# Attention with an adjacency mask: the softmax shift by two VectorE operations, the subtraction on GpSimd in halves, and a later adjacency load

## What was changed

`shift_of` was one VectorE operation that read two SBUF tiles (`maxes` and `lifts`, 128x8) with a minimum gathered into `shift`. It becomes a maximum over `maxes` (`top_of`) and a multiply and add on one column (`shift_of`), each with one SBUF tile as its input; the tile `lifts` and its setup go. The subtraction `lower_send` becomes two operations of 1024 columns each; the first stands before the adjacency load in GpSimd's order, the second after it. The load has one more wait: the transpose of the preceding unit, the last one issued, must have landed. On VectorE the first masked chunk of a unit moves ahead of the mask's conversion, and `mean_variance` and `add_eps` move back.

```diff
@@ -282,8 +281,9 @@
                 wait(pool, scores_taken, 2 * CH * (t - 1))
                 pool.dma_start(mask[:, t % 2, :], adj_tiles[:, t, :]).then_inc(first_adj_loaded[t], 16)
 
-            def load_adj(t, part):
-
+            def load_adj(t, part, unit, h, tile):
+
+                wait_apart(pool, sent[h], 16 * (tile + 1))
                 if isinstance(t, int) and t == FIRST_TILES:
                     pool.wait_ge(projected, len(jobs))
                 else:
@@ -297,11 +297,15 @@
                 wait_apart(pool, sent[h], 16 * tile)
                 nc.gpsimd.tensor_copy(d_parts[:, h, 0, :], rows[:, h, SEND_COLS]).then_inc(send_hi_ready, 1)
 
-            def lower_send(unit, h, tile):
-
-                wait_apart(pool, send_hi_ready, unit + 1)
-                nc.gpsimd.tensor_tensor(d_parts[:, h, 1, :], rows[:, h, SEND_COLS], d_parts[:, h, 0, :], ALU.subtract)\
-                  .then_inc(send_lo_ready, 1)
+            def lower_send(unit, h, part):
+
+                if part == 0:
+                    wait_apart(pool, send_hi_ready, unit + 1)
+                c = slice(part * HALF // 2, (part + 1) * HALF // 2)
+                sub = nc.gpsimd.tensor_tensor(d_parts[:, h, 1, c], rows[:, h, SEND_COLS][:, c], d_parts[:, h, 0, c],
+                                              ALU.subtract)
+                if part == 1:
+                    sub.then_inc(send_lo_ready, 1)
 
             def sum_up(tile, par):
 
@@ -340,6 +344,7 @@
             load_first_adj(1)
             upper_send(0, 0, 0)
             lower_send(0, 0, 0)
+            lower_send(0, 0, 1)
 
             def pair(p, last):
                 first = isinstance(p, int) and p == 0
@@ -355,12 +360,13 @@
                             inverse_deviation(tile - 2, r)
                     if not (last and k == 3):
                         upper_send(unit + 1, 1 - h, tile + h)
+                        lower_send(unit + 1, 1 - h, 0)
                     if h == 0 and not (first and r == 0) and not last:
-                        load_adj(tile + 2, 1)
+                        load_adj(tile + 2, 1, unit, h, tile)
                     elif h == 1 and not (last or (isinstance(p, int) and p == PAIRS - 2 and r == 1)):
-                        load_adj(tile + 3, 0)
+                        load_adj(tile + 3, 0, unit, h, tile)
                     if not (last and k == 3):
-                        lower_send(unit + 1, 1 - h, tile + h)
+                        lower_send(unit + 1, 1 - h, 1)
 
             pair(0, False)
             pair(1, False)
@@ -494,12 +500,16 @@
                                                scale=1.0, scalar=2 * MASKED, op0=ALU.add, op1=ALU.max,
                                                accum_out=maxes[:, h, j:j + 1]).then_inc(scores_taken, 1)
 
+            def top_of(unit, h):
+
+                wait_apart(dve, scores_taken, CH * (unit + 1))
+                nc.vector.tensor_reduce(top[:, h:h + 1], maxes[:, h, :], AX.X, ALU.max).then_inc(tops_ready, 1)
+
             def shift_of(unit, h):
 
-                wait_apart(dve, scores_taken, CH * (unit + 1))
-                nc.vector.tensor_tensor_reduce(out=lifted[:, :], in0=maxes[:, h, :], in1=lifts[:, :],
-                                               scale=neg_scale[:, :], scalar=FARTHEST, op0=ALU.add, op1=ALU.min,
-                                               accum_out=shift[:, h:h + 1]).then_inc(shifts_ready, 1)
+                wait_apart(dve, tops_ready, unit + 1)
+                nc.vector.tensor_scalar(shift[:, h:h + 1], top[:, h:h + 1], neg_scale[:, :], LIFT, ALU.mult, ALU.add)\
+                  .then_inc(shifts_ready, 1)
 
             def lower_turn(n, s):
                 dve.wait_ge(hi_ready, n + 1)
@@ -592,8 +599,10 @@
                 else:
                     h, j = divmod(n, CH)
                     mask_max(n, h, 0, 0, j, None)
-                    if n == CH:
+                    if n == CH - 1:
+                        top_of(0, 0)
                         shift_of(0, 0)
+            top_of(1, 1)
             shift_of(1, 1)
 
             for part in range(2):
@@ -607,14 +616,14 @@
                         if not end:
                             mask_max(g + j, h, tile + 1, 1 - r, j, unit)
 
+                    take(0)
                     if h == 1 and not last:
                         mask_half(tile + 2, r, 0)
                     elif h == 0 and not (first and r == 0) and not (last and r == 1):
                         mask_half(tile + 1, 1 - r, 1)
                     if h == 0 and not first:
                         leaky(tile - 2)
-                    take(0)
-                    if h == 1:
+                    elif h == 1:
                         invert_sums(tile, r)
                     take(1)
                     if h == 1 and not first:
@@ -626,13 +635,15 @@
                     if h == 0 and not first:
                         statistics(tile - 2, r)
                     take(5)
+                    lower_turn(2 * unit + 1, 2 * k + 1)
+                    take(6)
+                    take(7)
                     if h == 0 and not first:
                         mean_variance(tile - 2, r)
-                    lower_turn(2 * unit + 1, 2 * k + 1)
-                    take(6)
+                    if not end:
+                        top_of(unit + 2, h)
                     if h == 0 and not first:
                         add_eps(tile - 2, r)
-                    take(7)
                     if not end:
                         shift_of(unit + 2, h)
 
```

More of the change, by code:

```diff
@@ L26 @@
 WARM_BANKS = 6
-FARTHEST = 3.0e38
 FIRST_TILES = 3
@@ L79, in gnn_layer @@
         maxes = sb("maxes", [P, HEADS, CH], F32)
-        lifts = sb("lifts", [P, CH], F32)
-        lifted = sb("lifted", [P, CH], F32)
+        top = sb("top", [P, HEADS], F32)
         shift = sb("shift", [P, HEADS], F32)
@@ L135, in gnn_layer @@
         scores_taken = sem("scores_taken")
+        tops_ready = sem("tops_ready")
         shifts_ready = sem("shifts_ready")
@@ L163, in gnn_layer @@
         Q_COPIES = 16
-        SETUP_STEPS = 11
+        SETUP_STEPS = 10
         carrier = {name: sem(f"carrier_{name}") for name in ("DVE", "Pool", "SP")}
@@ L329, in _ @@
             nc.gpsimd.memset(power[:, :], -0.5).then_inc(power_ready, 1)
-            pool.wait_ge(peaks_ready, X_LOADS + 3)
+            pool.wait_ge(peaks_ready, X_LOADS + 2)
             nc.gpsimd.partition_all_reduce(peaks_all[:, :], peaks[:, :], P, bass.bass_isa.ReduceOp.max)\
@@ L536, in offset_of @@
                                         ALU.mult, ALU.mult).then_inc(offset_ready, 1)
-            nc.vector.memset(lifts[:, :], -LIFT * LIMIT ** 2 / SCALE).then_inc(peaks_ready, 1)
             nc.vector.memset(peaks[:, 7:8], 0.0).then_inc(peaks_ready, 1)
@@ L564, in _ @@
             dve.wait_ge(setup, 7)
-            nc.vector.tensor_scalar(lifts[:, :], lifts[:, :], recip2[:, 0:1], recip2[:, 1:2], ALU.mult, ALU.mult)\
-              .then_inc(setup, 1)
             nc.vector.tensor_scalar(exp_scale[:, :], qk_pow2[:, :], SCALE / LIMIT ** 2, None, ALU.mult).then_inc(setup, 1)
```

## What the kernel has to compute

```python
q, k, v = (x @ Wq), (x @ Wk), (x @ Wv)            # N = 4096 nodes, 2 heads of 64 columns
scores = jnp.einsum('nhd,mhd->hnm', q * SCALE, k)
scores = jnp.where(adj[None, :, :] > 0, scores, NEG_INF)
attn = jax.nn.softmax(scores, axis=-1)
sat = jnp.einsum('hnm,mhd->nhd', attn, v).reshape(N, V_DIM)
out = jnp.concatenate([sat[:SIZE_U] @ weightr, sat[SIZE_U:] @ weightd], axis=0) + bias
x = _layernorm(x + jax.nn.leaky_relu(out, negative_slope=0.01))
```

## Baseline

| What | Value |
| --- | --- |
| time, median of 3 runs | 652.54 us (650.79 to 653.35) |
| profiled execution | 652.07 us, its span 650.4 us |
| PE busy | 600.0 us (92%) |
| DVE busy | 595.1 us (91%) |
| ACT busy | 460.3 us (71%) |
| POOL busy | 467.7 us (72%) |
| L303 POOL subtraction, x64 | 261.9 us, mean 4093 ns |
| L298 POOL cast, x64 | 120.9 us, mean 1889 ns |
| L500 DVE shift, x64 | 42.2 us, mean 659 ns |
| adjacency loads to landing, x58 | median 6.3 us |
| DMA transposes to landing, x64 | median 8.6 us |

### Its profile

The page is one execution under the profiler, slowest core; times in us unless marked ns, Lnnn a source line. Parts: engine busy times, 40 slices in busy tenths (PEclk is TensorE's granted clock), DMA queues, the critical chain, the costliest instruction groups (busy, mean ns, idle before and its releaser), DMA issues.

```text
span 650.4 us, 19450 instructions
## 1 busy us (share of the span) xinstructions
PE 600.0 (92%) x6530; PEld 437.9 (67%) x6530; DVE 595.1 (91%) x1568; ACT 460.3 (71%) x567; POOL 467.7 (72%) x294
## 2 busy tenths in 40 slices
PE   6987999999999999999999999999999999999983
PEld 4444677667666766677666766676667666776772
DVE  4798999999999999999999999999999999999951
ACT  4555777867777778777877777777777787778761
POOL 1125787778777877788778877787778777887760
PEclk9997999999999999999999999999999999999987
DMA  8999999999999999999999999999999999999661
GB/s 184 214 215 194 171 183 173 185 160 180 173 181 167 174 171 183 168 169 183 179 170 168 176 178 174 168 180 173 179 168 174 172 182 168 169 185 178 121 122 39
DMA packets 285251, 111.41 MB, mean 171 GB/s; under 512 B 266800, under 2 KB 275760, under 8 KB 284720
## 3 DMA queue, kind: packets, MB, share of 16 engines
q1 hardware_dynamic: 276448, 77.61, 63.5%
q0 software_dynamic: 8784, 33.56, 32.5%
HBM read 69.73 MB, written 2.10 MB: 110 GB/s over the span
## 4 chain that ended last, share of the span: by engine, by line
PE 58%; DVE 14%; issue 14%; DMA 9%; ACT 2%; DVEq 1%; POOL 1%; SPq 1%; POOLq 0%; ACTq 0%
PE ps L672 15%; PE ps L656 14%; PE ps L657 12%; DVE rows L493 8%; PE ps L673 8%; PE ps L666 6%; DMA dt_parts<-d_parts 4%; DMA q_lo<-dt_parts 2%; DVE maxes L493 1%; DMA mask<-in_adj_dram 1%; DMA x_rows<-in_x_dram 1%; PE ps L708 1%; PE ps L709 1%; DVE p_lo L506 1%; PE ps L752 1%
## 5 line engine op out<-in xcount | busy, mean ns | idle before, releaser
L493 DVE CUSTOM_DVE_ANT_0 rows<-ps,mask 128x512 f32<-128x512 f32 x512 | 338.4, 682 | 12.5 <-PE ps L657 10.6
L381 ACT ACTIVATE rows<-rows,shift,exp_scale 128x2048 f32<-128x2048 f32 x128 | 268.6, 2099 | 4.5 <-DVE shift L500 4.4
L303 POOL TENSOR_TENSOR d_parts<-rows,d_parts 128x2048 f16<-128x2048 f32 x64 | 261.9, 4093 | 1.8
L656 PE MATMUL ps<-k_split,q_hi 128*128 128x512 f16 x512 | 196.7, 384 | 28.5 <-DVE maxes L493 23.6
L387 ACT CAST p_hi<-ps 128x1024 f16<-128x1024 f32 x128 | 128.7, 1005 | 122.7 <-PE ps L666 122.7
L298 POOL CAST d_parts<-rows 128x2048 f16<-128x2048 f32 x64 | 120.9, 1889 | 104.6 <-ACT rows L381 97.3
L657 PE MATMUL ps<-k_split,q_lo 128*128 128x512 f16 x512 | 194.8, 380 | 0.0
L506 DVE TENSOR_TENSOR p_lo<-ps,p_hi 128x1024 f16<-128x1024 f32 x128 | 155.3, 1213 | 1.7 <-ACT p_hi L387 1.6
L666 PE MATMUL ps<-ident,rows 128*128 128x128 f32 x1024 | 135.8, 277 | 3.0 <-ACT rows L381 3.0
L666 PEld LDWEIGHTS ps<-ident,rows 128*128 128x128 f32 x1024 | 119.0, 142 | 21.8 <-ACT rows L381 2.7
L656 PEld LDWEIGHTS ps<-k_split,q_hi 128*128 (+1 forms) x512 | 49.9, 97 | 94.1 <-DVE maxes L493 75.7
(11 more groups left out here) (67 smaller groups left out, 458.4 us busy)
## 6 DMA issues: line engine op xcount, KB each, us to landing
x_cols<-in_adj_dram POOLq DMA_DIRECT2D x58, 512.0 KB, 6.3
mask<-in_adj_dram POOLq DMA_DIRECT2D x3, 1024.0 KB, 8.8
x_rows<-in_x_dram SPq DMA_DIRECT2D x4, 512.0 KB, 5.7
out_dram<-normed SPq DMA_DIRECT2D x32, 64.0 KB, 5.9
q_hi<-dt_parts SPq DMA_DIRECT2D x4, 256.0 KB, 11.8
q_lo<-dt_parts SPq DMA_DIRECT2D x4, 256.0 KB, 13.9
dt_parts<-d_parts SPq DMA_TRANSPOSE x64, 8.6
q_hi<-dt_parts SPq DMA_DIRECT2D x4, 192.0 KB, 5.2
```

Source lines behind the costliest of these rows:

```text
L303: nc.gpsimd.tensor_tensor(d_parts[:, h, 1, :], rows[:, h, SEND_COLS], d_parts[:, h, 0, :], ALU.subtract)\
L381: nc.scalar.activation(rows[:, h, c], rows[:, h, c], ACT.Exp, bias=shift[:, h:h + 1], scale=exp_scale[:, :], accum_out=sums[:, par, h, par ...
L493: nc.vector.tensor_tensor_reduce(out=rows[:, h, c], in0=ps[:, SCORE + j % 2, :], in1=mask[:, tile_par, c], scale=1.0, scalar=2 * MASKED, o ...
L656: nc.tensor.matmul(ps[:, SCORE + j % 2, :], q_hi[:, h, tile_cols], k_split[:, h, c], start=True, stop=False)
```

## Measured

The kernel now needs 11.9% more time.

The changed kernel takes 729.69 us (median of 4 runs, 727.81 to 731.66) against 652.74 us before: the ratio is 1.1185, with a 95% interval of 1.1146 to 1.1224. It is 77 us slower.

The account below looks back on a forecast made before the run. The prediction took a new ring of transpose landing, load issue and half subtraction to bound the kernel: 10.1 us per unit, 0.85 us more over 58 units, +49 us less slack, 652.5 + 43 = about 695 us, range 664 to 716 us.

Parts of the forecast that it names:

- this ring: Transpose landing, load issue, second half of subtraction on GpSimd, next transpose: 10.1 us per unit, 0.85 us more than before.
- handing over: Passing from one step to the next between transpose, load issue and half subtraction: estimated at 0.15 us per unit.
- slack: Unspecified slack over the 58 units with a load, lowering the added time from 49 to 43 us.
- a landing of 7.3 us: Transpose from issue to landing, estimated between 6.7 us without a load beside it and 8.4 us with one.
- the shortest ring: Landing 6.7, load issue 0.6, half subtraction 2.05 and 0.15 us between steps: 9.5 us per unit.
- The prediction's other way: Transpose left alone lands in about 5.9 us, unit 8.8 us, about 626 us; faster by over 0.5%: chance 0.13.
- The shift as a closed ring: Shift held until GpSimd's subtraction ends, then exponential, cast, load issue, next subtraction: 9.25 us; opening it saves at most 0.5 us.

## Review

### Why the prediction had the right cause and too small a size

The main cause of the measured outcome is the load's added wait on the last transpose. It closes a ring: the transpose lands, GpSimd issues the load, GpSimd does the second half of the subtraction, and that releases the next transpose. Taken out of the changed kernel, the wait gives back 67.9 of the 77 us (661.8 us in place of 729.7 us); added alone to the kernel before, it makes 832.7 us. The prediction named this ring, and slower was the side it gave 0.84, but 729.7 us lies above its range of 664 to 716 us. The step that failed is the size of the ring: 0.15 us for handing over, where 0.98 us was measured, and 6 us taken off the sum for slack that was not there.

**The length of the ring.** The prediction summed a landing of 7.3 us, a load issue of 0.6 us, half a subtraction of 2.05 us and 0.15 us for handing over, to 10.1 us. Measured in one unit of the chain:

| Term | Predicted | Measured |
| --- | --- | --- |
| transpose, issue to landing | 7.3 us | 6.69 us |
| handing over: landing to the start of the load's issue, and end of the half to the next transpose | 0.15 us | 0.89 + 0.09 us |
| issue of the load | 0.6 us | 0.6 us |
| half of the subtraction | 2.05 us | 2.16 us |
| ring | 10.1 us | 10.43 us |

The failed term is the handing over: from the landing to the start of the load's issue GpSimd's queue took 0.89 us, and the prediction had 0.15 us for all steps of that kind together, an estimate for which it named no row. That is 0.83 us of each unit. It was partly hidden by a landing that it had 0.6 us too long. It had put the landing between 6.7 us without a load and 8.4 us with one, but a run with nothing but the VectorE part of the change lands its transposes in 6.7 us with the loads in nearly their old place, so the 8.4 us was not simply the price of a load.

Over the whole loop the unit follows from the first and the last of the 58 issues of the load, before and after:

```profile
L292 POOL DMA_DIRECT2D x_cols<-in_adj_dram x58: 567/580/599, 65.9 to 590.4; - x58
L292 POOL DMA_DIRECT2D x_cols<-in_adj_dram x58: 570/580/599, 67.6 to 668.0; - x58
```

That is 524.5 / 57 = 9.20 us before and 600.4 / 57 = 10.53 us after: 1.33 us more, where the prediction had 0.85 us.

**The slack.** From (10.1 - 9.25) x 58 = 49 us the prediction took 6 us off for slack that no row showed. There was none: with the measured units, (10.53 - 9.20) x 58 = 77 us, which is all of the 77 us measured.

**The floor of the ring.** It called 9.5 us the shortest ring, as if only a landing and GpSimd's work made it. With a quarter of the subtraction behind the load, 1 us less on GpSimd, the kernel took 735.4 us (733.5 to 738.4), no less than the 729.7 us with half; the landing grew from 6.7 to 7.9 us. The next transpose came closer behind the load, whose transfer is part of the cycle: with half the bytes of each load, part of the adjacency left out, that kernel took 711.0 us in its one run. That the size of a load enters is shown; why half of it gave only 24 us isn't settled. The prediction's other way, a transpose that lands in 5.9 us when left alone, did not come: none of the 64 landed in less than 6.7 us. The Trainium skill, DMA: Bandwidth & Descriptors, section Rules for kernel authors, says that DMAs issued from several engines all run on the same 16 DMA engines and interleave; the landing of 7.9 us close behind a load, against 6.7 us for the last transposes before the change, which have no load beside them, agrees.

**The DMA engines' busy share.** From 150 to 550 us it was 1.00 before and 0.84 after: the wait makes the DMA engines stand still behind each landing, for about 2 us of the unit, until a load is issued and its data starts. The prediction never read that share. It would not have given the size by itself: in the kernel before it was 1.23 from 302 to 306 us and 0.14 from 310 to 311 us, so the mean of 1.00 still held idle time, and this idle time grew by some 2.1 us per unit (the share was under 0.05 in 2% of 9.20 us before and in 22% of 10.53 us after) while the unit grew by 1.33 us.

**The shift as a closed ring.** The prediction held that the shift, kept back until the subtraction's end, closed the ring of 9.25 us before, and that freeing it was worth up to 0.5 us per unit. The hold is real: one shift began at 308.77 us, took 0.91 us for eight columns and ended with the subtraction, at 309.65 us. But ScalarE hardly waited for it. The waits of the kernel before say (us in total, times, longest):

```profile
ACT rows L381 <- DVE shift L500: 4.4, 2, 2.6
```

Two waits in 64 units: ScalarE came to the exponential no earlier anyway. What it did wait for, 65 times, were TensorE's transposes of the turn half, ahead of its casts of them:

```profile
ACT p_hi L387 <- PE ps L666: 122.7, 65, 5.4
```

With the two-op shift and none of the GpSimd side, and the first chunk in its old place, the time was 653.2 against 653.1 us. An end and a start that fall together were read as one waiting for the other.

**The order on VectorE.** The prediction passed over it. With GpSimd's side as before, the first masked chunk ahead of the mask's conversion costs 8.2 us (661.3 against 653.2 us). It is about what remains when the wait is taken out of the changed kernel (661.8 us, 9 us over before). That it is no extra term in the 77 us is argued and not shown: VectorE has 1% of the changed kernel's chain, but no run has the wait and the halves with the old order.

### What to carry to other kernels

A new wait on a DMA is to be followed round: if the waiting engine's next work releases the next DMA of the same kind, it is a ring, and its length is landing, wake-up, everything queued behind the wait, and any transfer that now stands between two of them. A wait that keeps two transfers apart can leave the DMA engines idle between them: here the same order of issues took 661.8 us without the wait and 729.7 us with it. Before crediting a shorter operation, read who waited for its result, in number and in time.

### What the runs showed of the hardware that was not expected

- A VectorE operation of eight columns with two SBUF inputs took between 221 and 3512 ns in the kernel before, and in 61 of 64 units it ended within 0.1 us of the end of GpSimd's subtraction. The two operations with one SBUF input took 161 to 164 ns and 212 to 215 ns in all 64 units of the changed kernel. The Trainium skill, SBUF — State Buffer, section Who interferes with whom, says that a VectorE instruction with two SBUF inputs contends with a GpSimd instruction that reads SBUF and one with at most one, outside the two-port modes, does not; the traces agree.
- The mask's conversion, bf16 to bf16 with one input, is held too: in the changed kernel it took 1548 ns median and up to 3052 ns, without the added wait 690 ns. One started at 303.23 us beside a subtraction that ended at 304.19 us, and ended at 304.75 us. Of its 58 conversions 49 started during a subtraction, and 48 of these ended 0.55 to 0.57 us after that subtraction's end, whenever they had started.
- In the changed kernel it took 1.49 us from the landing of a transpose to the start of the GpSimd work behind the load that it released, of which the load's issue itself was 0.58 us.
